# Graph attention and relation layers on one core: other queues and another order of work while the steps are laid out

## What was changed

Three things change, all in the first part.

1. The nine edge loads are issued by GpSimd, behind its fills; SyncE keeps the weights' loads and the stores.
2. VectorE makes `dst_last` first, then the step tables up to `steptile`, and only then casts `src` and `et`, makes `packed` and fills `chain_cut`. TensorE waits for `packed` only ahead of the second expansion.
3. `FILL` goes from (24, 32, 34) to (24, 31, 34): seven blocks between the count and the first expansion, three behind the second.

```diff
-FILL = (24, 32, 34)
+FILL = (24, 31, 34)
...
# load_edges, GpSimd
                 nc.gpsimd.memset(first.xin[:, NB - 1, :], 0.0).then_inc(s_last, 1)
+                pool.wait_ge(s_fill, 5)
+                for q, src in ((1, k.a["dst"]), (0, k.a["src"]), (2, k.a["edge_type_200"])):
+                    pool.dma_start(edges[0:EFULL, q, :], src[0:EFULL * RW].rearrange("(p j) -> p j", j=RW)).then_inc(s_in, 16)
+                    pool.dma_start(edges[EFULL:ROWS, q, 0:ELAST],
+                                 src[EFULL * RW:E].rearrange("(p j) -> p j", p=1)).then_inc(s_in, 16)
+                dst_rows = k.a["dst"][0:EFULL * RW].rearrange("(p j) -> p j", j=RW)
+                with nc.allow_non_contiguous_dma(reason="one element of each partition"):
+                    pool.dma_start(prev_i[1:ROWS, :], dst_rows[:, RW - 1:RW]).then_inc(s_in, 16)
+                    pool.dma_start(next_i[0:EFULL - 1, :], dst_rows[1:EFULL, 0:1]).then_inc(s_in, 16)
+                    pool.dma_start(next_i[EFULL - 1:EFULL, :],
+                                 k.a["dst"][EFULL * RW:EFULL * RW + 1].rearrange("(p j) -> p j", p=1)).then_inc(s_in, 16)
# load_edges, SyncE: the same nine loads and their wait are gone
-                sp.wait_ge(s_fill, 5)
-                for q, src in ((1, k.a["dst"]), (0, k.a["src"]), (2, k.a["edge_type_200"])):
-                    sp.dma_start(edges[0:EFULL, q, :], ...
...
                 for n in range(SPLIT):
                     first.store(sp, n)
...
# lay_out_steps, VectorE
-                for n in ("src", "dst", "et"):
-                    v.tensor_copy(flt[n][:, :], ints[n]).then_inc(s_dstf, 1)
+                v.tensor_copy(flt["dst"][:, :], ints["dst"]).then_inc(s_dstf, 1)
                 link(v.tensor_copy(prev_f[:, :], prev_i[:, :]))
                 link(v.tensor_copy(next_f[:, :], next_i[:, :]))
-                dve.wait_ge(s_dstf, 3)
+                dve.wait_ge(s_dstf, 1)
...
-                link(v.scalar_tensor_tensor(out=packed[:, :], in0=flt["et"][:, :], scalar=float(SRC_END),
-                                            in1=flt["src"][:, :], op0=ALU.mult, op1=ALU.add))
-                v.scalar_tensor_tensor(out=packed[:, :], in0=first_f[:, :], scalar=float(SRC_END * ET_END),
-                                       in1=packed[:, :], op0=ALU.mult, op1=ALU.add).then_inc(s_dstf, 1)
-                link(v.memset(k.chain_cut[:, :, :, :], -BIG))
                 link(v.memset(k.block_of[:, 0:LEAD], 0))
...
                 for g in range(TPR):
                     v.tensor_scalar(steptile[:, g, :], tile_of[0:ROWS, :], k.tile_no[0:ROWS, g:g + 1], None,
                                     ALU.is_equal).then_inc(s_sel, 1)
+                for n in ("src", "et"):
+                    v.tensor_copy(flt[n][:, :], ints[n]).then_inc(s_dstf, 1)
+                dve.wait_ge(s_dstf, 4)
+                (the two lines of packed and the memset of chain_cut, as above)
...
# lay_out_steps, TensorE
                 project(FILL[0], FILL[1])
-                pe.wait_ge(s_dstf, 5)
+                pe.wait_ge(s_dstf, 2)
                 pe.wait_ge(s_sel, TPR)
                 for q, x in enumerate((dst_last, packed)):
+                    if q == 1:
+                        pe.wait_ge(s_dstf, 5)
                     for g in range(TPR):
```

More of the change, by code:

```diff
@@ L643, in _ @@
                                     ALU.is_equal).then_inc(s_sel, 1)
+                for n in ("src", "et"):
+                    v.tensor_copy(flt[n][:, :], ints[n]).then_inc(s_dstf, 1)
+                dve.wait_ge(s_dstf, 4)
+                link(v.scalar_tensor_tensor(out=packed[:, :], in0=flt["et"][:, :], scalar=float(SRC_END),
+                                            in1=flt["src"][:, :], op0=ALU.mult, op1=ALU.add))
+                v.scalar_tensor_tensor(out=packed[:, :], in0=first_f[:, :], scalar=float(SRC_END * ET_END),
+                                       in1=packed[:, :], op0=ALU.mult, op1=ALU.add).then_inc(s_dstf, 1)
+                link(v.memset(k.chain_cut[:, :, :, :], -BIG))
                 dve.wait_ge(s_exp, 1)
```

## The program it belongs to

```python
def _gat(x, src, dst, W, a_src, a_dst, b, heads, ch, concat):
    n = x.shape[0]
    h = (x @ W).reshape(n, heads, ch)
    es = (h * a_src).sum(-1)
    ed = (h * a_dst).sum(-1)
    e = jax.nn.leaky_relu(es[src] + ed[dst], SLOPE)
    m = jax.ops.segment_max(e, dst, num_segments=n)
    w = jnp.exp(e - m[dst])
    den = jax.ops.segment_sum(w, dst, num_segments=n)
    alpha = w / den[dst]
    msg = h[src] * alpha[:, :, None]
    out = jax.ops.segment_sum(msg, dst, num_segments=n)
    out = out.reshape(n, heads * ch) if concat else out.mean(axis=1)
    return out + b
...
edge_index = jnp.stack([src, dst])
# L0: two _gat layers, with a LayerNorm and a ReLU between them
x = _layernorm(x + L0(x, edge_index, ...))
# L1: messages (x[src] + rel_emb[type]) @ weight_neighbor, weighted with exp(leaky_relu(score)),
# summed by dst, ReLU, plus a self-loop product
x = _layernorm(x + L1(x, ..., src, dst, edge_type_200))
```

## The kernel as it stood

| what | value |
| --- | --- |
| median of 3 runs | 3731.6 us (3731.24 to 3737.43) |
| profiled execution, its own time | 3738.84 us |
| its span | 3737.0 us |
| TensorE's granted clock, mean | 0.802 |
| busy: TensorE, VectorE, ScalarE, GpSimd | 75%, 73%, 73%, 65% of the span |
| ScalarE's last instruction of `load_edges` | begins at 52.58 us |
| TensorE's first of `lay_out_steps` | begins at 57.94 us |
| SyncE issues the nine edge loads | from 4.28 to 26.97 us |
| one block projected, TensorE undisturbed | 1.11 us from block to block |

### One profiled run, no edit

One profiled execution on the slowest core, in us unless ns is written; L12 is line 12 of the kernel. 1 busy time (PEld: TensorE's weight loads), 2 busy tenths in 40 slices (PEclk: granted clock), 3 DMA queues, 4 the chain that ended last, 5 costly groups with the idle time before them and its releaser, 6 DMA issues. The chain is left out here.

```text
span 3737.0 us, 79025 instructions
## 1 busy us (share of the span) xinstructions
PE 2799.6 (75%) x12202; PEld 1720.3 (46%) x12203; DVE 2710.0 (73%) x9198; ACT 2734.0 (73%) x7769; POOL 2415.8 (65%) x2514
## 2 busy tenths in 40 slices
PE   6476776767767447877878787757888888888888
PEld 4344444444444334545555555554333334444357
DVE  3577777777777856666666767686888888888875
ACT  2278787877877568998998999757666666666643
POOL 0477777777776047777777777406777777777730
PEclk8777777777677767687675767758999999999999
DMA  4444444444443145555555555345454544445442
GB/s 133 141 131 135 134 130 135 130 134 133 130 134 101 54 128 160 161 151 160 162 151 162 160 153 161 97 144 154 141 144 138 144 139 144 145 139 144 139 135 69
DMA packets 235517, 512.08 MB, mean 137 GB/s; under 512 B 65048, under 2 KB 127590, under 8 KB 235318
## 3 DMA queue, kind: packets, MB, share of 16 engines
q0 software_dynamic: 119808, 329.87, 31.7%
q1 hardware_dynamic: 111845, 176.63, 14.6%
q10 hardware_dynamic: 3664, 3.67, 0.4%
HBM read 476.02 MB, written 33.95 MB: 136 GB/s over the span
## 5 line engine op out<-in xcount | busy, mean ns | idle before, releaser
L940 POOL DMA_INDIRECT ring<-h_rows,idx x1664 | 1601.2, 962 | 731.1 <-issue 374.2
L1260 PE MATMUL sum<-ring,hot 128*128 128x264 f32 (+1 forms) x3328 | 1410.1, 552 | 38.2 <-ACT ring L1035 10.6
L1035 ACT ACTIVATE ring<-ring 128x64 f32<-128x64 f32 (+1 forms) x4160 | 1187.4, 364 | 1.4 <-issue 1.4
L1084 DVE TENSOR_TENSOR acc<-acc,sum 128x264 f32 (+1 forms) x1664 | 704.7, 423 | 483.1 <-PE sum L1260 458.3
L1754 POOL DMA_INDIRECT rows<-x_rows,idx x832 | 806.1, 969 | 360.2 <-issue 207.2
L1974 PE MATMUL sum<-rows,hot 128*128 128x458 f32 x1664 | 799.5, 593 | 169.7 <-DVE hot L1869 160.9
L1260 PEld LDWEIGHTS sum<-ring,hot 128*128 128x128 f32 x3328 | 753.7, 258 | 214.7 <-issue 60.0
L1062 DVE TENSOR_SCALAR hot<-iota_row,dst_step 128x128 f32<-128x128 f32 x1664 | 501.0, 301 | 100.9 <-PE sum L1260 78.4
L1878 DVE TENSOR_TENSOR acc<-acc,sum 128x458 f32 x832 | 523.6, 629 | 50.3 <-DVE acc L1878 21.8
L1974 PEld LDWEIGHTS sum<-rows,hot 128*128 128x128 f32 x1664 | 286.4, 196 | 419.4 <-DVE hot L1869 198.3
L1772 ACT ACTIVATE distance<-iota_row,et_step 128x200 f32<-128x200 f32 x832 | 374.7, 450 | 27.3 <-issue 13.8
(11 more groups left out here) (280 smaller groups left out, 3255.5 us busy)
## 6 DMA issues: line engine op xcount, KB each, us to landing
dlow<-dst_local_by_step SPq DMA_DIRECT2D x156, 512.0 KB
ring<-h_rows,idx POOLq DMA_INDIRECT x1664
elow<-relation_by_step SPq DMA_DIRECT2D x52, 512.0 KB
rows<-x_rows,idx POOLq DMA_INDIRECT x832, 2.8
x_rows<-xin SPq DMA_DIRECT2D x52, 128.5 KB, 2.4
x_block<-x_rows SPq DMA_DIRECT2D x52, 128.0 KB
x_and_loop_rows<-x_and_loop SPq DMA_DIRECT2D x52, 128.0 KB
h_rows<-hout SPq DMA_DIRECT2D x49, 130.0 KB, 2.1
```

What stands on the lines that cost most here:

```text
L940: pool.indirect_dma_start(out=ring[:, r * U + u, 0:D + C], out_offset=None, in_=rows_d, in_offset=bass.IndirectOffsetOnAxis(ap=idx[:, r * ...
L1035: last = nc.scalar.activation(ring[:, slot, o], ring[:, slot, o], ACT.Copy, scale=ring[:, slot, D + c:D + c + 1])
L1084: v.tensor_tensor(o, o, ps[u % 4][:, 0:W], ALU.add).then_inc(s_acc, 1)
L1260: nc.tensor.matmul(ps[u % 4][:, 0:W], hot[:, u, :], ring[:, r * U + u, :], start=True, stop=True).then_inc(s_mm, 1)
```

## Expected

The seven buffers were taken to bind in load_edges and VectorE in lay_out_steps. Savings of 12 and 6 us, together 18, gave 3713 us, between 3704 and 3725, from 3737.

## Measured

The edit hardly moved the run time (-0.48%).

The changed kernel took 3716.85 us (median of 6 runs, 3709.27 to 3720.13) beside 3733.39 us for the kernel before (6 runs); the ratio is 0.9952, with a 95% interval of 0.9941 to 0.9964. That is 16.5 us between the medians, and 13 to 22 us by the interval.

A forecast was written before the change was run, and what follows sets the result against it.

The forecast's parts named there:

- the larger half: In load_edges: the wait for a store goes and TensorE's slow restart is spared; counted as 12 us saved.
- the smaller half: In lay_out_steps: steptile comes earlier and part of the first expansion's slow start may be spared; counted as 6 us.
- SyncE comes to its first store only behind the edge loads; with SyncE free, the wait goes.: In load_edges: the first store comes only at 27.02; with SyncE free, ScalarE's wait of 11.91 us goes.
- The descent count is the next bound, up to 1.5 us.: In load_edges: the count needs the edges; landing at 35.7 as before costs some 1.5 us, earlier costs nothing.
- A restart worth one us.: In load_edges: TensorE restarted slowly behind the gap; sparing that is worth about one us more.
- VectorE frees 5.1 us ahead of steptile.: In lay_out_steps: two casts, two packings and the fill with its gap go from ahead of steptile, 5.1 us.
- The shorter gap may spare part of the slow start; 6 us in all.: In lay_out_steps: the first expansion took 12.27 us, the equal second 9.94; part may be spared, 6 us for the phase.
- The moved block falls into a wait of 1.47 us.: In lay_out_steps: the block moved behind the second expansion falls into a wait of 1.47 us there.
- The long layers stay as they are.: Behind the first part: the change acts only on some 130 of 3737 us, and the long layers should not change.

## Review

### Why the prediction was right or wrong

The time of 3716.85 us lies within the forecast range of 3704 to 3725, and the first part got 18.5 us shorter where 18 were counted. That the sum fits so closely is in part luck: the larger half came out a little below its count (11.3 us for 12) and the smaller half above it (7.2 for 6). The larger half came only in kernels whose edges also arrived some 16 us earlier, which the forecast allowed for but did not count on, and its reason stopped short of why SyncE was late.

**The main cause of the outcome** is the edge loads of 111 rows. Issued by SyncE they used few of the DMA engines: between 20 and 26 us these were 20% busy at 77 GB/s, and by the trace's records of single packets no more than three edge rows were under way at once (four for an instant). SyncE was held for up to 8.93 us in one issue. Its first store of a projected block left at 27.02, though the block was ready at 16.3, and freed its buffer only at 35.91, when the edges had just arrived as well. So ScalarE stood still for 11.91 us for want of a free buffer, some 3 us before that store left and 8.9 behind it. With GpSimd issuing the same loads up to 16 packets of edges were under way at once, the edges were in at 20.0 us in place of 35.7, and the phase ended 11.3 us earlier. That it is the shape of the loads, and not loads and stores sharing a queue, is shown by a kernel that left both on SyncE in their old order and only cut each load of 111 rows into 96 and 15 (those of single elements likewise): SyncE was through with the edge loads at 11.1 us in place of 26.97, the edges were in at 19.2, and the phase ended 11.1 us earlier. The second cause is VectorE's new order, 7.2 us.

By the Trainium skill's page DMA: Bandwidth & Descriptors, section Why a DMA increments its semaphore by 16 and not by 1, a DMA from SyncE runs on the largest number of engines up to 16 that divides the outer dimension of both sides: 3 for 111 rows, 16 for 96, 15 for 15, while some direct copies from GpSimd use 16 engines with the rows shared out rounded up. Three of sixteen is 19%, an estimate by that rule, beside the 20% measured between 20 and 26 us, a small part of it blocks of x; the trace agrees, with three rows under way at once before and up to 16 packets with the rows cut or issued by GpSimd.

**Step by step:**

- *SyncE comes to its first store only behind the edge loads; with SyncE free, the wait goes.* The wait went, all 11.91 us of it. What the step lacked is why SyncE was late. It stopped at the order of the queue, with the edge loads ahead of the stores, and that order was not the cause. Moving the stores to GpSimd and leaving the loads where they were also ended that wait, and yet brought lay_out_steps forward by only 3.5 us: the edges then arrived at 39.65, TensorE waited 2.23 us for the descent count and 2.04 us for a block of x, and another 2.3 us went behind ScalarE's last read. Keeping the order and cutting the loads brought 11.1.
- *The descent count is the next bound, up to 1.5 us.* It cost nothing, because the edges came 16 us earlier than in the kernel before (20.0 against 35.7). With late edges it is a bound indeed: the kernel with only the stores moved, its edges at 39.65, showed 2.23 us there, and a slow restart behind it.
- *A restart worth one us.* Block 0 to block 20 took 36.39 us of ScalarE before (15.90 to 52.29) and 23.12 after (17.60 to 40.72): 13.27 us less, of which 11.91 are the wait and the other 1.4, in the main, the restart at a granted clock of 0.50. Against this, the first block was read 1.70 us later, since ScalarE's issue of the x loads took 12.85 us in place of 11.09. The forecast had no such term; and the kernel with only VectorE's order changed also showed 12.29 with its edge loads untouched, so it is not shown to be the change's doing. It counts now, since no later wait hides it, and another 0.25 us went between ScalarE's last read and lay_out_steps. In sum 11.3 us, where 12 were counted.
- *VectorE frees 5.1 us ahead of steptile.* Exact: the first expansion began 22.94 us into lay_out_steps before and 17.81 after.
- *The shorter gap may spare part of the slow start; 6 us in all.* This term was sized too low: 7.2 us were measured. The first expansion took 12.27 us with its first 4.1 us at a granted clock of 0.50, behind a wait of 5.88 us; behind 2.02 us it took 10.02 at 1.00. That is 2.25 us, where the count of 6 left 0.9 for it beside the 5.1. 0.50 is the lower of the clock's two levels, 1.2 GHz against 2.4 in the Trainium skill's page TensorE: Matmul & The Clock Gate, section What's actually happening; the trace agrees, with float32 products at 0.69 us apart in the slow stretch and 0.35 in the fast one.
- *The moved block falls into a wait of 1.47 us.* It does (0.36 left), but it opens one of equal size ahead of steptile. With the rest of the change and the blocks placed as before, lay_out_steps took 68.78 us, the same as with the change. This part of the change is worth nothing by itself, and the forecast did not say so.
- *The long layers stay as they are.* Nothing shows otherwise. Their stretch took between 3594.5 and 3603.1 us in seven traces with the same code, more than the whole of VectorE's gain. So the time of one run says little of a change of this size, and the marks within the first part say a great deal.

What stays open: by what means a slow load holds SyncE in the issue of a later one; and why TensorE's first start is slow for about a microsecond longer in some traces than in others, which makes the same load_edges differ by 1.1 us.

### What to carry to other kernels

When a queue is held for microseconds in issuing a few kilobytes, or the DMA engines are a fifth busy while a load is still awaited, look at the row counts of the loads ahead of it before moving anything to another queue: cutting 111 rows into 96 and 15 was worth as much here as another engine's queue. When two things are late behind one cause, freeing one of them leaves the other as the bound; here the stores alone, issued by GpSimd, brought 3.5 us of 11.3. And a block moved from one wait of TensorE into another is worth nothing where a third engine sets the end of both.

### What the runs showed of the hardware

Two things were not expected. The same nine loads were issued in 22.7 us by SyncE (4.28 to 26.97) and in 5.0 us by GpSimd (4.57 to 9.60), at 0.5 to 0.7 us each; SyncE itself needed 6.8 us (4.28 to 11.10) for fourteen once they were cut, so the slow issue came from the shape of the loads and not from SyncE. And TensorE's granted clock was at 0.50 behind a wait of 5.88 us but not behind one of 2.02; behind 4.47, 5.17 and 5.33 us the same expansion took 11.71, 12.99 and 12.82 us, and behind 0.43, 0.74 and 2.02 us it took 10.0 each time.
